# First learning step of a test-time-memory kernel: who fills the weights, scales the values and clears the momenta

### What does this kernel compute?

```python
k = _l2norm(x_t @ Wk); v = x_t @ Wv                  # x is group-normed before
lr = MAX_LR * mean(sigmoid(x_t @ w_lr)); forget, eta = mean(sigmoid(...)), mean(sigmoid(...))
g = grad(mean((_mlp(params, k) - v) ** 2))           # _mlp: h + gelu(h @ w1) @ w2, two blocks
new_mom = eta * mom - lr * g                         # mom0 = 0
new_params = p * (1.0 - forget) + new_mom            # params0: w1_0, w2_0, w1_1, w2_1, same for each batch
# after 32 steps: final = mean of params over the batches; x = x + _mlp(final, _l2norm(x @ Wq))
```

### Which lines change?

- The weights' per-batch copies are made by GpSimd in `prepare`, right after the start weights have been loaded, and no longer by ScalarE and VectorE in `learn`.
- The values `vs` were scaled by VectorE (steps 0 to 15) and GpSimd (16 to 31) at the end of `prepare`; now VectorE scales steps 0 to 23 and ScalarE steps 24 to 31, in eight instructions. VectorE no longer waits for GpSimd's last subtraction before it. ScalarE also takes the last copy of q.
- GpSimd clears the momenta, and fills the pad rows, behind its part of the first forward. The sync engine's fill of `f_xg` waits for the pad rows.
- The first matmul reads `kf` itself; `kt` is gone. ScalarE's table is loaded by a one-column activation.
- TensorE gets matmuls whose result nobody reads: three ahead of its wait for the gates' sigmoid, two at its end in `prepare`, each 128 x 384.

```diff
@@ -73,6 +73,10 @@
 
             return xs[:, 16 * (c % 2):16 * (c % 2) + 16, :].rearrange("p (t h) f -> p t (h f)", h=2)
 
+        def q_block(g):
+
+            return sb["qf"][:, :, 4 * g:4 * g + 4, :].rearrange("p b t c -> p t b c")
+
         with nc.Block() as block:
             @block.sync
             def _(sp):
@@ -132,6 +136,12 @@
                 nc.scalar.activation(sig[:, :, :], proj[:, :, 384:387].rearrange("p t g -> p g t"), ACT.Sigmoid).then_inc(sig_ready, 1)
                 for g in range(2 * NCK - 2, 2 * NCK):
                     k_turned(g)
+                act.wait_ge(coef_ready, 1)
+                act.wait_ge(k_pad_v, NCK + 1)
+                for t in range(T - CH, T):
+                    nc.scalar.mul(sb["vs"][:, t, :], proj[:, t, 256:384], sb["coef"][:, t, 8:9])
+                act.wait_ge(qk_turned, 4 * NCK - 1)
+                nc.scalar.copy(q_block(2 * NCK - 1), ps[5][:, :].rearrange("p (t b c) -> p t b c", t=4, b=B))
                 for h in range(2):
                     act.wait_ge(dot_done, h + 1)
                     nc.scalar.mul(sb["kdot"][:, 16 * h:16 * h + 16, :].rearrange("p t c -> p (t c)"), ps[h][:, :], float(C))
@@ -180,6 +190,10 @@
                     nc.tensor.matmul(ps[t % 4][:, 0:NP], xg[:, t, :, :].rearrange("p b c -> p (b c)"), wcat[:, :],
                                      start=True, stop=True).then_inc(proj_done, 1)
 
+                def unused(n):
+                    for _ in range(n):
+                        nc.tensor.matmul(ps[2][:, 0:384], ident, wcat[:, 0:384], start=True, stop=True)
+
                 def dots(g):
 
                     pe.wait_ge(qk_ready, min(g + 2, T // 4))
@@ -196,6 +210,7 @@
                 pe.wait_ge(proj_ready, T)
                 for g in range(2 * NCK - 4):
                     dots(g)
+                unused(3)
                 pe.wait_ge(sig_ready, 1)
                 for b in range(B):
                     nc.tensor.matmul(ps[3][:, 64 * b:64 * b + 64], cst[:, C_SEL + 128 * b:C_SEL + 128 * b + 128],
@@ -206,17 +221,18 @@
                     turns(g)
                 for g in range(2 * NCK - 4, 2 * NCK):
                     dots(g)
+                unused(2)
 
             @block.gpsimd
             def _(pool):
                 nc.gpsimd.memset(sb["kf"][:, T, :], 0.0).then_inc(k_pad_v, 1)
+                pool.wait_ge(load_p, 16 * 4)
+                for k in PARAMS:
+                    nc.gpsimd.tensor_copy(sb["w" + k][:, :, :], sb["first" + k][:, :].rearrange("p (a n) -> p a n", a=1).to_broadcast([128, B, 256]))
                 for c in range(NCK):
                     st_ = slice(CH * c, CH * c + CH)
                     pool.wait_ge(qk_normed, c + 1)
                     nc.gpsimd.tensor_tensor(proj[:, st_, 256:384], sb["ktok"][:, st_, :], proj[:, st_, 256:384], ALU.subtract).then_inc(k_pad_v, 1)
-                pool.wait_ge(k_pad_v, NCK + 1)
-                pool.wait_ge(coef_ready, 1)
-                nc.gpsimd.tensor_tensor(sb["vs"][:, T // 2:T, :], proj[:, T // 2:T, 256:384], sb["coef"][:, T // 2:T, 8:9].to_broadcast([128, T // 2, 128]), ALU.mult)
 
             @block.vector
             def _(dve):
@@ -257,7 +273,7 @@
                 def q_turned(g):
                     dve.wait_ge(qk_turned, 2 * g + 1)
 
-                    nc.vector.tensor_copy(sb["qf"][:, :, 4 * g:4 * g + 4, :].rearrange("p b t c -> p t b c"),
+                    nc.vector.tensor_copy(q_block(g),
                                           ps[4 + g % 2][:, :].rearrange("p (t b c) -> p t b c", t=4, b=B)).then_inc(q_copied, 1)
 
                 for c in range(NCK):
@@ -282,11 +298,9 @@
                     nc.vector.tensor_scalar(sb["coef"][:, :, 4 + b], gates[:, b, 0, :], -1.0, 1.0, ALU.mult, ALU.add)
                 nc.vector.tensor_scalar(sb["coef"][:, :, 8], ps[3][:, 256:256 + T], -MAX_LR * 2.0 / (C * D), None, ALU.mult).then_inc(coef_ready, 1)
                 dve.wait_ge(coef_ready, 1)
-                dve.wait_ge(k_pad_v, NCK + 1)
-
-                nc.vector.tensor_tensor(sb["vs"][:, 0:T // 2, :], proj[:, 0:T // 2, 256:384], sb["coef"][:, 0:T // 2, 8:9].to_broadcast([128, T // 2, 128]), ALU.mult)
-                for g in range(2 * NCK - 2, 2 * NCK):
-                    q_turned(g)
+                dve.wait_ge(k_pad_v, NCK)
+                nc.vector.tensor_tensor(sb["vs"][:, 0:T - CH, :], proj[:, 0:T - CH, 256:384], sb["coef"][:, 0:T - CH, 8:9].to_broadcast([128, T - CH, 128]), ALU.mult)
+                q_turned(2 * NCK - 2)
 
 
 def learn(nc, st, sb):
@@ -300,7 +314,7 @@
         M = {k: buf("m" + k, [128, B, 256]) for k in PARAMS}
         WT = {k: buf("wt" + k, [128, B, 256]) for k in ("21", "11", "20")}
         KW = {k: buf("kw" + k, [128, B, 256]) for k in PARAMS}
-        kt, kx, kk, ke, kc, sk = (buf(n, [128, 128]) for n in ("kt", "kx", "kk", "ke", "kc", "sk"))
+        kx, kk, ke, kc, sk = (buf(n, [128, 128]) for n in ("kx", "kk", "ke", "kc", "sk"))
         keep_lr, keep, eta = buf("keep_lr", [128, B + 1]), buf("keep", [128, B]), buf("eta", [128, B])
         lr, none = keep_lr[:, B:B + 1], buf("none", [128, B])
 
@@ -324,7 +338,7 @@
         kept = {k: sem("l_kept" + k) for k in PARAMS}
         gelu_ready, sq_ready, dd_ready = sem("l_gelu"), sem("l_sq"), sem("l_dd")
         u_ready, tanh_ready, slope_ready = ([sem(f"l_{n}{l}") for l in range(2)] for n in ("u", "tanh", "slope"))
-        kt_in, lr_in, keep_in, eta_in = sem("l_kt_in"), sem("l_lr_in"), sem("l_keep_in"), sem("l_eta_in")
+        lr_in, keep_in, eta_in = sem("l_lr_in"), sem("l_keep_in"), sem("l_eta_in")
         kx_ready, kk_ready, ke_ready, kc_ready, sk_ready = (sem("l_" + n) for n in ("kx_in", "kk_in", "ke_in", "kc_in", "sk_in"))
         A0, H1, A1, Y, DG1, DH1, DG0 = range(1, 8)
         TG0, TH1, TG1, TDP, TDA1, TDH1 = range(1, 7)
@@ -352,9 +366,10 @@
 
             return {"21": (ps_b, ps_b), "11": (ps_a, ps_b), "20": (ps_a, ps_h)}[k][h][:, :]
 
-        def rotated(engine, forward, backward):
+        def rotated(engine, forward, backward, between=lambda: None):
 
             forward(-1, grads=False)
+            between()
             with engine.Fori(0, T - 1) as t:
                 backward(t)
                 forward(t)
@@ -431,15 +446,18 @@
                     pool.wait_ge(kept["21"], t + 1)
                     add(t, "21", G21)
 
-                nc.gpsimd.memset(none[:, :], 0.0).then_inc(kt_in, 1)
-                nc.gpsimd.memset(sb["padrow"][:, :, 1:2], 0).then_inc(pad_ready, 1)
-                nc.gpsimd.iota(sb["padrow"][:, :, 0:1], [[128, sb["padrow"].shape[1]]], base=2 * B * S, channel_multiplier=1).then_inc(pad_ready, 1)
-                nc.gpsimd.tensor_copy(kt[:, :], sb["kf"][:, 0, :]).then_inc(kt_in, 1)
-                for k in ("21", "11", "20", "10"):
-                    for h in range(2):
-                        nc.gpsimd.memset(M[k][:, half(h), :], 0.0).then_inc(mom_ready, 1)
-                pool.wait_ge(kt_in, 2)
-                rotated(pool, forward, backward)
+                def cleared():
+                    for k in ("21", "11", "20", "10"):
+                        for h in range(2):
+                            nc.gpsimd.memset(M[k][:, half(h), :], 0.0).then_inc(mom_ready, 1)
+                    nc.gpsimd.memset(sb["padrow"][:, :, 1:2], 0).then_inc(pad_ready, 1)
+                    nc.gpsimd.iota(sb["padrow"][:, :, 0:1], [[128, sb["padrow"].shape[1]]], base=2 * B * S, channel_multiplier=1).then_inc(pad_ready, 1)
+
+                for i, k in enumerate(PARAMS):
+                    nc.gpsimd.memset(none[:, i:i + 1], 0.0).then_inc(w_ready[k], 2)
+                for k in PARAMS:
+                    pool.wait_ge(w_ready[k], 2)
+                rotated(pool, forward, backward, cleared)
 
             @block.scalar
             def _(act):
@@ -508,13 +526,8 @@
                     keep_of(t, "10", range(B))
 
 
-                nc.scalar.activation(g[0][:, :], sb["first10"][:, :], ACT.Gelu_apprx_tanh).then_inc(table_loaded, 1)
+                nc.scalar.activation(g[0][:, 0:1], sb["first10"][:, 0:1], ACT.Gelu_apprx_tanh).then_inc(table_loaded, 1)
                 act.wait_ge(table_loaded, 1)
-                for k in ("20", "21"):
-                    for b in range(B):
-                        i = nc.scalar.copy(W[k][:, b, :], sb["first" + k][:, :])
-                        if b % 2:
-                            i.then_inc(w_ready[k], 1)
                 rotated(act, forward, backward)
 
             @block.vector
@@ -597,11 +610,6 @@
                     slope_times(t, 0, ps_b, DG0)
 
                 nc.vector.memset(sb["pad"][:, :], 0.0).then_inc(pad_ready, 1)
-                for k in ("10", "11"):
-                    for b in range(B):
-                        i = nc.vector.tensor_copy(W[k][:, b, :], sb["first" + k][:, :])
-                        if b % 2:
-                            i.then_inc(w_ready[k], 1)
                 rotated(dve, forward, backward)
 
             @block.tensor
```

(4 more changed lines are left out.)

### Where does the old version spend its time?

One profiled execution on the slowest core, in us unless ns is written; L12 is line 12 of the kernel. 1 busy time (PEld: TensorE's weight loads), 2 busy tenths in 40 slices (PEclk: granted clock), 3 DMA queues, 4 the chain that ended last, 5 costly groups with the idle time before them and its releaser, 6 DMA issues. The chain is left out here.

```text
span 998.8 us, 24052 instructions
## 1 busy us (share of the span) xinstructions
PE 756.4 (76%) x7837; PEld 476.0 (48%) x7837; DVE 722.1 (72%) x1821; ACT 617.7 (62%) x1382; POOL 587.0 (59%) x760
## 2 busy tenths in 40 slices
PE   2967888888888888888888859956475522999960
PEld 2554445444454444444444424421164421899950
DVE  4485887888878788787887862669777771777747
ACT  3656777777777777777777723228543321988840
POOL 0145777677776777867768749820006674466660
PEclk8887999999999999999999959977855555999995
DMA  7009999990000000000000024014001112233317
GB/s 229 1 2 206 158 204 140 9 4 0 0 0 0 0 0 0 0 0 0 0 0 0 0 53 118 1 54 135 3 1 41 48 51 59 69 94 89 95 52 250
DMA packets 105404, 54.07 MB, mean 54 GB/s; under 512 B 42624, under 2 KB 96664, under 8 KB 105360
## 3 DMA queue, kind: packets, MB, share of 16 engines
q1 hardware_dynamic: 98976, 43.34, 27.8%
q0 software_dynamic: 4544, 9.38, 2.9%
q10 hardware_dynamic: 1840, 0.79, 0.3%
HBM read 21.49 MB, written 29.44 MB: 51 GB/s over the span
## 5 line engine op out<-in xcount | busy, mean ns | idle before, releaser
L528 DVE SCALAR_TENSOR_TENSOR l_m<-l_m,l_eta,lp_g 128x256 f32<-128x256 f32 x512 | 219.5, 476 | 46.5 <-PE lp_g L641 26.0
L383 POOL TENSOR_TENSOR s_w<-l_kw,l_m 128x512 f32<-128x512 f32 x192 | 238.3, 1277 | 12.3 <-DVE l_m L528 12.3
L476 ACT ACTIVATE l_kw<-s_w,l_keep_lr 128x256 f32<-128x256 f32 x384 | 171.3, 507 | 0.0
L1333 POOL DMA_INDIRECT f_yg<-f_yr,f_xmeta x78 | 78.4, 1005 | 54.5 <-DVE f_yr L1663 41.7
L1328 POOL DMA_INDIRECT f_xg<-f_xrow,f_place x64 | 63.3, 989 | 54.3 <-DVE f_place L1559 35.7
L469 ACT COPY l_wt<-lp_b 128x512 f32<-128x512 f32 x96 | 56.4, 588 | 27.8 <-PE lp_b L634 27.8
L1308 ACT ACTIVATE f_hh<-fp_v,f_bcol 128x256 f32<-128x256 f32 x156 | 61.2, 476 | 13.1 <-PE fp_v L1428 9.7
L388 POOL TENSOR_TENSOR l_kw<-s_w,l_keep 128x512 f32<-128x512 f32 x64 | 65.1, 1035 | 0.0
L634 PE MATMUL lp_b<-s_cst,s_w 128*128 128x128 f32 x384 | 62.2, 285 | 2.2 <-ACT s_w L515 1.3
L634 PEld LDWEIGHTS lp_b<-s_cst,s_w 128*128 128x128 f32 x384 | 43.3, 142 | 32.1 <-ACT l_wt L469 13.7
L1428 PE MATMUL fp_v<-f_xf,s_w_hi 128*128 128x256 bf16 x312 | 55.4, 280 | 1.4 <-DVE f_xmeta L1643 1.0
(11 more groups left out here) (320 smaller groups left out, 1998.0 us busy)
## 6 DMA issues: line engine op xcount, KB each, us to landing
f_xg<-s_pad SPq DMA_DIRECT2D x1, 17280.0 KB, 107.1
f_xt<-f_xg SPq DMA_DIRECT2D x39, 130.0 KB
r_w<-in_L_ffn_W_dram SPq DMA_DIRECT2D x16, 256.0 KB, 3.1
s_w<-f_yg SPq DMA_DIRECT2D x16, 256.0 KB, 3.8
xs<-in_x_dram SPq DMA_DIRECT2D x4, 512.0 KB, 6.9
t_w<-in_L_ffn_W_dram SPq DMA_DIRECT2D x8, 256.0 KB
out_dram<-s_x SPq DMA_DIRECT2D x8, 256.0 KB, 3.1
s_xsh<-s_xl SPq DMA_DIRECT2D x4, 448.0 KB, 3.5
```

The costliest lines, as they stand in the source:

```text
L383: nc.gpsimd.tensor_tensor(W[k][:, half(h), :], KW[k][:, half(h), :], M[k][:, half(h), :], ALU.add).then_inc(w_ready[k], 1)
L476: m = nc.scalar.mul(KW[k][:, b, :], W[k][:, b, :], keep_lr[:, b:b + 1])
L528: i = nc.vector.scalar_tensor_tensor(out=M[k][:, b, :], in0=M[k][:, b, :], scalar=eta[:, b:b + 1], in1=ps_g[b][:, 0:256], op0=ALU.mult, op ...
L1333: nc.gpsimd.indirect_dma_start(sb["yg"][:, :], bass.IndirectOffsetOnAxis(ap=xmeta[:, j, a, 0:1].bitcast(mybir.dt.int32), axis=0), yr[j % R ...
```

### How long did it take before?

| | us |
|---|---|
| median of 3 runs | 999.18 |
| lowest, highest | 995.9, 999.75 |
| the profiled execution: time | 1000.6 |
| the profiled execution: span on the core | 998.8 |
| busy PE, DVE, ACT, POOL in the whole span | 756.4, 722.1, 617.7, 587.0 |

### Faster or slower?

Change in run time: -0.31%.

The changed kernel took 995.11 us in the median of 9 runs (993.69 to 995.84), the kernel before 999.18 us (993.65 to 999.85). The ratio is 0.9969, with a 95% interval of 0.9955 to 0.9984: 1.6 to 4.5 us faster. The profiled execution took 995.15 us, and its span is 993.3 us.

The account below looks back on a forecast made before the run. Between about 60 and 90 us, the end of the preparation and then the first learning step's chain were taken to set the time. 2.5 + 2.4 + 2.5 - 1.5 = 5.9 us off 999.2 gave 993.3 us, range 988.5 to 998.

Parts of the forecast that it names:

- the clock's term: First learning step: five unused matmuls keep TensorE's clock up over the seam; 2 to 4 us removed, counted as 2.5.
- End of the preparation: Preparation's end: scaling 24 steps takes VectorE about 3.6 us without GpSimd beside it, ScalarE ends last; 2.5 us removed.
- From the block's start to the first gelu: Learning block's entry: with both engines' weight copies gone, only table load and a short activation precede the gelu; 2.4 us removed.
- The group norm: Preparation: GpSimd's weight copies start near 19 us beside VectorE's 2.98 us scaling, on which TensorE waits; 1.5 us added.
- just about fit: First learning step: the momenta's clearing, 4.63 us, moves behind GpSimd's forward part and fits ahead of the first gradient.

### Why the forecast had the direction and, within its range, the size

**The main cause.** The kernel became faster since two waits around the start of the learning block went away. One is VectorE's scaling of the values, which GpSimd's scaling beside it had stretched to 5.76 us: with that part alone put back, the stretch from the last chunk's reduction to the block's start took 15.87 us again instead of 12.94 (before 15.86). The unused matmuls are needed for 1.61 of these 2.92 us. The other is the copying of the start weights ahead of the first gelu: with the copies alone put back into the block, the first gelu came 3.98 us behind the start instead of 1.53 (before 4.19). Together that is 5.6 us; 1.1 us were lost again at the group norm, where GpSimd's copies of the weights held VectorE back. Another 1.1 us lie between the first and the second gelu, but 1.00 of them is a pause in the trace before that no part of the change accounts for. At the first-layer gelu of the second step the changed kernel was 5.57 us ahead in the traces, 4.6 without that pause; the medians differ by 4.07 us (999.18 and 995.11), with an interval of 1.6 to 4.5 us.

**The total.** 993.3 us was forecast, in a range of 988.5 to 998, from a sum of -5.9 us. 995.11 us was measured, and -5.57 us in the traces. The direction was right; the gain in the medians was two thirds of the sum. Faster was given a chance of 0.60 and the same 0.33: at a mark of 2% the same came true, with a ratio of 0.9969. That the traces come so near to the sum is in part luck. Three terms came out better than forecast, by 0.42, 0.26 and 0.38 us; the clock's term, 2.5 us, gave nothing; and the pause of 1.00 us in the one trace before fills most of what was missing.

**End of the preparation: -2.5 us forecast, -2.92 measured.** ScalarE ended last, as forecast (70.30 and 1.08 us of dot copies). VectorE's 24 steps took 4.54 us, not 3.6: they were started while GpSimd's last subtraction still ran. The lines of GpSimd, before and changed:

```profile
66.16 3.64 POOL L219 TENSOR_TENSOR s_vs<-proj,s_coef 128x2048 f32<-128x2048 f32 x1
...
65.03 2.20 POOL L235 TENSOR_TENSOR proj<-s_ktok,proj 128x1024 f32<-128x1024 f32 x1 [5.30 <-DVE s_ktok L292]
```

In the old arrangement VectorE started with GpSimd at 66.2 and ended at 71.96, 2.16 us behind GpSimd's end at 69.80; 2,048 elements a partition take it at most 2.46 us by an estimate, twice its 1.23 us for 1,024, so it had hardly moved until GpSimd was done. The changed kernel bears this out: its 3,072 elements ended at 70.43, 3.20 us behind the end of GpSimd's subtraction at 67.23. That is 1.07 us for each 1,024 elements, where the old arrangement has 1.08. The Trainium skill, "SBUF — State Buffer", section "Who interferes with whom", states that a VectorE instruction with two SBUF inputs contends with a GpSimd instruction that reads SBUF, and calls the contention for the shared ports an exclusive lock; the trace agrees, with VectorE's end at 2.16 and 3.20 us behind GpSimd's.

**From the block's start to the first gelu: -2.4 us forecast, -2.66 measured.** With ScalarE's and VectorE's copies gone, only the table load of 1.28 us and a one-column activation of 0.20 us were left. The prediction read rightly that ScalarE's own copies stood ahead of the gelu in its queue: the first matmul had been done 1.1 us earlier in the kernel before (75.43 and 1.08 us against the gelu at 77.63).

**The clock in the first step: -2.5 us forecast, nothing gained; this step failed.** The claim was that the five unused matmuls keep the clock up over the seam between preparation and learning and that the first forward then runs at full. The first half held: at the block's start the clock was at full in all six traces with unused matmuls and halved in both without. The second half didn't. TensorE was idle for nearly all of the time from 72.9 to 75.0 us inside the forward itself, waiting for gelu and copies, and the granted clock halved, at 0.50 until 85.3 us. So the first step, from gelu to gelu, still took 18.92 us against 20.03 before and 15.5 us in the steady steps, and the 1.11 us between them are not the clock's. The lines that part them, before:

```profile
77.78 1.11 PE L634 MATMUL lp_b<-s_cst,s_w 128*128 128x128 f32 x4 [1.27 <-ACT s_w L515]
...
79.36 0.37 ACT L462 COPY l_gf<-lp_t 128x256 f32<-128x256 f32 x1 [1.09 <-PE lp_t L628]
...
95.26 0.50 PE L648 MATMUL lp_g<-l_dh,l_g 32*128 32x128 f32 x8
...
96.49 0.50 PE L648 MATMUL lp_g<-l_dh,l_g 32*128 32x128 f32 x8 [0.73 <-issue]
```

and changed:

```profile
74.08 0.37 ACT L480 COPY l_gf<-lp_t 128x256 f32<-128x256 f32 x1 [0.25 <-PE lp_t L636]
...
90.69 0.73 PE L656 MATMUL lp_g<-l_dh,l_g 32*128 32x128 f32 x16
```

- From the gelu to the copy `l_gf` of its transpose it took 1.73 us before and 0.91 changed, 0.82 less. TensorE turns a weight ahead of the gelu's output, and that weight waited for ScalarE's copies. With the unused matmuls left out, so at half the clock but with no copies, it took 1.17 us: 0.56 us belong to the weights and 0.26 to the clock.
- From there to `l_dp`, the first gradient of the step on VectorE (88.43 and 83.15), both took 9.07 us. From it to the first `l_da` (90.83 and 86.26) it took 2.40 us before and 3.11 changed, 0.71 more: the clock was full again 0.5 us behind the start of `l_dp` before, and 2.1 us behind it in the changed kernel.
- From there to the second `l_da` both took 4.57 us, and from that to the second gelu 2.26 us before and 1.26 changed. In the trace before, TensorE stood still in the middle of one group of 16 matmuls, where the program has no wait (`issue` marks idle time for which the trace shows nothing that was waited for): its second half began 1.23 us behind the first, where the changed kernel does the whole group in 0.73. The seven other traces have 1.25 to 1.29 us for this stretch. No run shows what the pause was.

So in this pair the clock gave 0.26 us and took 0.71. Nearly closing the idle time at the seam with two more unused matmuls didn't prevent the fall: the clock halved 3.5 us behind the block's start all the same, against 3.4. It came back after 3.4 us in that run, and the step took 16.57 us, 2.5 less than the 19.03 of the kernel before without its pause. So the price put on the clock was fair; what failed was that it would stay up. What the unused matmuls did buy lay elsewhere: without them the last turns took 1.06 instead of 0.60 us each, and the stretch to the block's start 1.61 us longer. The four measured combinations for that stretch are 15.86 us (old scaling, no unused matmuls), 15.87 (old scaling, with them), 14.55 (new scaling, none) and 12.94 (new scaling, with them). So in the old arrangement the slow turns cost nothing, as VectorE's scaling hid them; only once the scaling was short did they count, and these 1.61 us are part of the 2.92 us above, not on top of them.

**The group norm: +1.5 us forecast, +2.45 at the first projection, +1.12 at the last chunk's reduction.** The collision was foreseen, its size only as a guess. GpSimd's fills waited for the load until 21.07 us, not 19 as forecast, and then took 4.90 us, beside which VectorE's four scalings took 5.08 instead of 2.98 us and a tiny instruction ahead of them 0.59 instead of 0.16 us. The same section of the Trainium skill's page "SBUF — State Buffer" states that a VectorE scaling in a mode with two ports is blocked by a GpSimd instruction that came first, for the whole of it; the trace agrees, as the two engines took their instructions in turn, and the eight together took 6.17 us (21.07 to 27.24). With the fills held back until the scaling was done, VectorE took 2.98 us again, the fills 3.98, the block started 2.0 us earlier and the second gelu came 2.26 us earlier. Over all traces the fills cost 1.1 to 2.8 us at the last reduction (58.70 to 59.46 us in five traces with the overlap, 56.70 to 57.58 in three without). In the traces of before and after, 1.3 of the 2.45 us were absorbed by the clock: it was full from 30.9 us before and from 30.6 us after, although TensorE had begun 2.45 us later, so fewer projections ran at half. With the fills held, it was full from 29.1 us for the same beginning as before. The Trainium skill, "TensorE: Matmul & The Clock Gate", section "What's actually happening", states that the gate's window runs freely and isn't tied to the kernel, so the point of change varies between executions; the 30.9 us before and 29.1 with the fills held agree, as TensorE began at 24.84 and 24.92 us there with the same work.

**The clears "just about fit" behind the first forward.** They did, and they would have fitted at the front as well: with them back there, the start of the block and the second gelu lay 20.19 us apart, against 20.45. That part of the change is worth nothing once the copies are gone from the block.

**What stays open.** The spread of the clock's rise, 79.0 to 88.9 us over eight traces, goes with a first step of 16.6 to 19.8 us (20.0 before, with the pause), and no run says how much of that is the kernel's order and how much the execution's. What the pause in the trace before was stays open too, and so does whether it comes in every execution of that kernel. The stretch behind the last gelu also differs by up to 2.9 us between traces (428.05 us with the values scaled as before, 430.4 in the changed kernel, 431.0 with the clears first), though nothing was altered there.

### What carries over to other kernels?

Work moved to an idle GpSimd is free only where no VectorE instruction on the path lies beside it and is held back; look at what lies over the new place, and put one more wait in front of it (here on the end of the group norm, worth 2.0 us at the block's start in one pair of traces, some 0.9 of them by an earlier rise of the clock) when something does. Before pricing a slow stretch of TensorE, see whether another engine ends later: the slow turns became worth 1.6 us only when the scaling that hid them was shortened. Unused matmuls held the clock here over the gap that they filled, at the end of the preparation; they didn't help against gaps inside the work that followed. And when a term of a sum seems to come true, follow the stretch from mark to mark: here 1.11 us looked like the clock's and were 0.56 us of the weights' copies, a pause of 1.00 us in one trace, and a clock that cost 0.45.

### What did the runs show of the hardware that was not expected?

- The halved clock came and went at different places in nearly equal programs. With TensorE idle for 4.7 us ahead of the block (values scaled as before) the clock stayed at full until 75.7 us, and in another run, with the weights copied in the block, it fell at about 70.0 us after 2.1 us of idle time.
- With the clears on GpSimd beside them, VectorE's eight copies of 128 x 256 took 4.10 us, and without 1.63 us; the eight clears of 128 x 512 took 4.63 us beside those copies and 3.78 us without.
- A tiny instruction of VectorE on 128 x 4 elements took 0.59 instead of 0.16 us while GpSimd copied 128 x 1024: the wait went by GpSimd's instruction (1.03 us, ending at 22.10; VectorE's ended at 22.12) and not by the size of its own.
